# One-hot blocks as the stationary operand of the out sums, with a transpose before the gate products

**Trace summary.** One profiled execution on the slowest core, in us unless ns is written; L12 is line 12 of the kernel. 1 busy time (PEld: TensorE's weight loads), 2 busy tenths in 40 slices (PEclk: granted clock), 3 DMA queues, 4 the chain that ended last, 5 costly groups with the idle time before them and its releaser, 6 DMA issues.

```text
span 1425.7 us, 28192 instructions
## 1 busy us (share of the span) xinstructions
PE 1224.7 (86%) x7237; PEld 1011.4 (71%) x7237; DVE 650.1 (46%) x1479; ACT 567.1 (40%) x1490; POOL 848.4 (60%) x870
## 2 busy tenths in 40 slices
PE   2466779888889999558898999899999998999977
PEld 1344557666677777357898999899988876666755
DVE  5874323332535433424454555555533335453432
ACT  6222334333522333233444445555555553224312
POOL 4677777777767765677777777777776711100100
PEclk9986899999999999879999999999999999999979
DMA  6465576666769996567777878788843300100100
GB/s 185 135 208 185 196 228 222 213 220 225 231 200 366 303 289 226 177 217 234 248 243 229 253 247 266 246 259 260 259 145 93 105 13 19 37 28 10 38 19 17
DMA packets 120356, 259.98 MB, mean 182 GB/s; under 512 B 22402, under 2 KB 46856, under 8 KB 120200
## 3 DMA queue, kind: packets, MB, share of 16 engines
q1 hardware_dynamic: 81256, 153.84, 34.9%
q0 software_dynamic: 37632, 103.01, 21.7%
q10 hardware_dynamic: 1312, 1.31, 0.3%
HBM read 196.36 MB, written 61.74 MB: 181 GB/s over the span
## 4 chain that ended last, share of the span: by engine, by line
PE 51%; POOL 18%; issue 15%; DMA 6%; DVE 4%; ACT 3%; ACTq 2%; POOLq 2%; DVEq 0%; SPq 0%
PE low_banks L1207 13%; PE bank L1002 12%; POOL XROW L686 12%; PE low_banks L1236 6%; POOL rows_by_source L674 6%; PE low_banks L1002 6%; DMA XROW<-xn_rows,source_rows 4%; PE low_banks L1245 3%; PE bank L1097 3%; ACT rings L889 2%; PE bank L1160 2%; DMA rows_by_source<-rings,places_by_source 2%; POOLq L660 1%; ACTq L409 1%; DVE AGG_in L1389 1%
## 5 line engine op out<-in xcount | busy, mean ns | idle before, releaser
L674 POOL DMA_INDIRECT rows_by_source<-rings,places_by_source x392 | 404.7, 1032 | 157.1 <-issue 115.5
L686 POOL DMA_INDIRECT XROW<-xn_rows,source_rows x392 | 395.7, 1010 | 138.7 <-issue 106.5
L1207 PE MATMUL low_banks<-XROW,rings 128*128 x984 | 277.7, 431 | 67.5 <-ACT rings L850 35.6
L889 ACT ACTIVATE rings<-XROW,small 128x256 f32 x492 | 209.7, 496 | 257.0 <-POOLq L690 185.2
L1236 PE MATMUL low_banks<-rings 128*128 128x128 f32 x1968 | 245.9, 279 | 48.8 <-ACT rings L889 48.7
L1236 PEld LDWEIGHTS low_banks<-rings 128*128 128x128 f32 x1968 | 235.7, 195 | 58.0 <-issue 53.2
L848 ACT ACTIVATE rings<-low_banks x123 | 125.6, 1021 | 362.3 <-PE low_banks L1207 265.2
L1207 PEld LDWEIGHTS low_banks<-XROW,rings 128*128 128x128 f32 x984 | 198.2, 212 | 99.7 <-issue 71.7
L1245 PE MATMUL low_banks<-rings 128*128 128x128 f32 x1968 | 237.0, 277 | 0.0
L1245 PEld LDWEIGHTS low_banks<-rings 128*128 128x128 f32 x1968 | 229.5, 194 | 0.2 <-issue 0.2
L1487 DVE SCALAR_TENSOR_TENSOR rings<-rings,target_no 128x512 f32<-128x512 f32 x123 | 91.3, 744 | 130.6 <-PE low_banks L1207 125.2
(11 more groups left out here) (326 smaller groups left out, 1374.0 us busy)
## 6 DMA issues: line engine op xcount, KB each, us to landing
rings<-rows_by_source SPq DMA_DIRECT2D x123, 514.0 KB
rings<-edges_by_target SPq DMA_DIRECT2D x123, 512.0 KB, 5.2
rows_by_source<-rings,places_by_source POOLq DMA_INDIRECT x392, 4.4
XROW<-xn_rows,source_rows POOLq DMA_INDIRECT x392
xn_rows<-XROW SPq DMA_DIRECT2D x5, 640.0 KB, 8.9
x_plus_mix_rows<-AGG_in SPq DMA_DIRECT2D x5, 640.0 KB, 8.6
x_again<-x_plus_mix_rows SPq DMA_DIRECT2D x5, 640.0 KB, 4.4
AGG_in<-in_x SPq DMA_DIRECT2D x4, 640.0 KB, 8.1
```

Source lines behind the costliest of these rows:

```text
L674: gp.indirect_dma_start(row_dram[:, :], On(ap=ADDR[:, k:k + 1], axis=0), GST[q % 4][:, j, :], None).then_inc(s_sc[q % 4], 16)
L686: gp.indirect_dma_start(GATH[q % 4][:, j, :], None, xn_dram[:, :], On(ap=SRCI[:, k:k + 1], axis=0)).then_inc(s_ga[q % 4], 16)
L889: last = act.activation(GW_ROWS[i % 2][:, j, :], GATHF[:, ds(at, C)], ACT.Copy, scale=RELW[:, i % 4, j:j + 1])
L1207: last = mm(low[:, ds((slot + (j * C + 1)).with_bounds(min_val=j * C + 1, max_val=1025 + j * C), C - 1)], OHT[i % 2][:, j * P:(j + 1) * P] ...
```

**Old kernel.**

| | before |
|---|---|
| median of 3 runs | 1426.46 us (1415.36 to 1428.99) |
| profiled execution, its own time | 1427.47 us |
| its span | 1425.7 us |
| PE busy | 1224.7 us (86%) |
| PE weight loads busy | 1011.4 us (71%) |
| VectorE busy | 650.1 us (46%) |
| ScalarE busy | 567.1 us (40%) |
| GpSimd busy | 848.4 us (60%) |
| in sums (L1236), PE matmul busy | 245.9 us, x1968, mean 279 ns |
| out sums (L1245), PE matmul busy | 237.0 us, x1968, mean 277 ns |

**Task.**

```python
feat_in = h @ W_in + b_in
feat_out = h @ W_out + b_out
a_in = segment_sum(feat_in[src] * iw[:, None], dst, num_segments=N)
a_out = segment_sum(feat_out[dst] * ow[:, None], src, num_segments=N)
a = concatenate((a_in, a_out), axis=1)
xi = a @ W_x2i + b_x2i
hh = h @ W_h2h
# two gates from halves of xi and hh, then h = new + gate * (h - new)
```

**Modification.** An out-sum entry is computed as 128 nodes by 256 channels: each one-hot block (128 x 128) is loaded as weights and 256 columns of the returned rows pass through it, four matmuls for an entry where there were eight of 128 columns. The sums lie in AGG_out as rows, so VectorE adds into 256 contiguous columns. Ahead of its gate products each group is transposed by TensorE in three "turns" (four, four and two blocks of 128 x 128), and ScalarE copies them back over the same area. The turns of a group stand in the list of parts ahead of the gate products of the group before. The list has 55 parts in place of 40, spread over the same slots, and ScalarE takes a part four slots after TensorE's in place of six parts after it. `transposes`, called for a turn, was there already.

```diff
+def part_list():
+    def turns(g):
+        return [("turn", g, w) for w in range(3)]
+    parts = turns(0)
+    for g in range(NG):
+        parts += turns(g + 1) if g + 1 < NG else []
+        parts += [("gate", g, q) for q in range(8)]
+    return parts
...
-            products = -(-(8 * NG - made) // left)
+            products = -(-(len(PARTS) - made) // left)
...
-        AOUT = cut(F1, 0, KC, NP)
+        AOUT_ROWS = cut(F1, 0, NB, C)
+        AOUT = [cut(F1, g * GB * C, KC, GN) for g in range(NG)]
...
 # ScalarE
+                if kind == "turn":
+                    b = part_bank(n)
+                    if q == 0:
+                        last = part_bank(n + 2)
+                        after_turns([b, part_bank(n + 1), last], full[last].n + 1)
+                    full[b].want(act)
+                    if q < 2:
+                        act.activation(AOUT[g][:, q, 0:GN - P], bank[b][:, 0:GN - P], ACT.Copy).then_inc(free[b], 1)
+                    else:
+                        act.activation(AOUT[g][:, :, GN - P:GN], bank[b][:, 0:KC * P].rearrange("p (k n) -> p k n", k=KC),
+                                       ACT.Copy).then_inc(free[b], 1)
+                    return
...
-                for n in range(max(parts.start - PART_BANKS, 0), parts.stop - PART_BANKS):
+                for n in plan_2[i - 4][1] if i >= 4 else ():
                     gate_part(n)
...
 # TensorE
+                if kind == "turn":
+                    turned[g].append(transposes(lambda j: AOUT_ROWS[:, g * GB + j, :], q))
+                    return
+                if q == 0:
+                    taken(turned[g])
...
-                    for k in range(KC):
-                        for j in range(QC):
-                            last = mm(bank[2 + c % 2][:, k * P:(k + 1) * P], CROW[c % 4][:, j, k * P:(k + 1) * P], OHC[c % 2][:, j, :],
-                                      start=j == 0, stop=j == QC - 1)
+                    for j in range(QC):
+                        last = mm(bank[2 + c % 2][:, 0:C], OHC[c % 2][:, j, :], CROW[c % 4][:, j, 0:C],
+                                  start=j == 0, stop=j == QC - 1)
...
 # VectorE
-                    o = AOUT[:, :, ds(at1, P)]
-                    v.tensor_tensor(o, o, bank[2 + c % 2][:, 0:KC * P].rearrange("p (k n) -> p k n", k=KC), ALU.add).then_inc(s_ca, 1)
+                    o = F1[:, ds(at1, C)]
+                    v.tensor_tensor(o, o, bank[2 + c % 2][:, 0:C], ALU.add).then_inc(s_ca, 1)
```

More of the change, by code:

```diff
@@ L91, in entry_plan @@
             for i in range(ENT)]
+def part_list():
[6 more added lines that the diff above has]
+    return parts
+PARTS = part_list()
 def slot_plan():
@@ L102, in slot_plan @@
             left = ENT - s
-            products = -(-(8 * NG - made) // left)
+            products = -(-(len(PARTS) - made) // left)
         slots.append((range(done, upto), range(made, made + products)))
         done, made = upto, made + products
-    assert done == ENT and made == 8 * NG
+    assert done == ENT and made == len(PARTS)
     return slots
@@ L176, in gps_layer, with ysum @@
         VROW = cut(F1, 0, NB, KC, P + 1)
-        AOUT = cut(F1, 0, KC, NP)
+        AOUT_ROWS = cut(F1, 0, NB, C)
+        AOUT = [cut(F1, g * GB * C, KC, GN) for g in range(NG)]
         XMIX = cut(F0, 0, NB, C)
-        YSUM = [AOUT[:, 0], AOUT[:, 1], OG[:, 0], OG[:, 1]]
+        def ysum(m, g):
+            return AOUT[g][:, m, :] if m < 2 else OG[:, m - 2, g * GN:(g + 1) * GN]
         BC = [cut(RING, o, 2, QE) for o in (0, 2 * QE, 4 * QE)]
@@ L858, in part_bank, with after_turns @@
                 return 8 - PART_BANKS + n % PART_BANKS
+            def after_turns(banks, n):
+                act.wait_ge(s_full[banks[2]], n)
             def gate_part(n):
-                g, q = divmod(n, 8)
+                kind, g, q = PARTS[n]
+                if kind == "turn":
[10 more added lines that the diff above has]
+                    return
                 m, h = divmod((q + 4) % 8, 2)
@@ L871, in gate_part @@
                 full[b].want(act)
-                act.activation(YSUM[m][:, g * GN + h * HN:g * GN + (h + 1) * HN], bank[b][:, 0:HN], ACT.Copy).then_inc(free[b], 1)
-            for i, (outs, parts) in enumerate(slot_plan()):
+                act.activation(ysum(m, g)[:, h * HN:(h + 1) * HN], bank[b][:, 0:HN], ACT.Copy).then_inc(free[b], 1)
+            plan_2 = slot_plan()
+            for i, (outs, _) in enumerate(plan_2):
                 g = group_of(entry(act, 0, i))
@@ L896, in _ @@
                                    bias=entry_off[1][:, c:c + 1]).then_inc(s_key, 1)
-                for n in range(max(parts.start - PART_BANKS, 0), parts.stop - PART_BANKS):
+                for n in plan_2[i - 4][1] if i >= 4 else ():
                     gate_part(n)
-            for n in range(8 * NG - PART_BANKS, 8 * NG):
-                gate_part(n)
+            for _, parts in plan_2[ENT - 4:]:
+                for n in parts:
+                    gate_part(n)
             for b in range(8 - PART_BANKS, 8):
@@ L943, in gates @@
                         act.wait_ge(s_free[b], n)
-                    y = YSUM[m][:, g * GN:(g + 1) * GN]
+                    y = ysum(m, g)
                     if m < 2:
@@ L1216, in _ @@
             assert next(turn, "done") == "done" and next(more_lists, "done") == "done"
+            turned = [[] for _ in range(NG)]
             def gate_part(n):
-                g, q = divmod(n, 8)
+                kind, g, q = PARTS[n]
+                if kind == "turn":
[3 more added lines that the diff above has]
+                    taken(turned[g])
                 m, h = divmod((q + 4) % 8, 2)
                 seg = slice(g * GN + h * HN, g * GN + (h + 1) * HN)
-                pairs = [(WC[1][:, k, m * P:(m + 1) * P], AOUT[:, k, seg]) for k in range(KC)]
+                pairs = [(WC[1][:, k, m * P:(m + 1) * P], AOUT[g][:, k, h * HN:(h + 1) * HN]) for k in range(KC)]
                 if m < 2:
@@ L1740, in _ @@
                         onehots_out(c + 1)
-                    at1 = tile_at(entry(dve, 1, c), P)
+                    at1 = (tile_at(entry(dve, 1, c), P) << 1).with_bounds(min_val=0, max_val=(NB - 1) * C)
                     dve.wait_ge(s_cm, c + 1)
@@ L1744, in _ @@
                         dve.wait_ge(s_ca, c)
-                    o = AOUT[:, :, ds(at1, P)]
-                    v.tensor_tensor(o, o, bank[2 + c % 2][:, 0:KC * P].rearrange("p (k n) -> p k n", k=KC), ALU.add).then_inc(s_ca, 1)
+                    o = F1[:, ds(at1, C)]
+                    v.tensor_tensor(o, o, bank[2 + c % 2][:, 0:C], ALU.add).then_inc(s_ca, 1)
                 for n in parts:
-                    g, q = divmod(n, 8)
+                    kind, g, q = PARTS[n]
                     m, h = divmod((q + 4) % 8, 2)
                     b = 8 - PART_BANKS + n % PART_BANKS
-                    if q < 4:
+                    if kind == "gate" and q < 4:
                         full[b].want(dve)
-                        y = YSUM[m][:, g * GN + h * HN:g * GN + (h + 1) * HN]
+                        y = ysum(m, g)[:, h * HN:(h + 1) * HN]
                         v.tensor_tensor(y, y, bank[b][:, 0:HN], ALU.add).then_inc(free[b], 1)
```

**Outcome.** New time over old: 1.0112, so slower.

The kernel takes 1436.70 us (median of 4 runs, 1434.54 to 1438.97) where the kernel before took 1422.18 us in the 4 runs beside it: 1.0112 times as long, 95% interval 1.0073 to 1.0152. The profiled execution took 1437.96 us, its span is 1436.2 us, and that of before was 1425.7 us.

A forecast was written before the change was run, and what follows sets the result against it. TensorE was taken to bound the second pass only from 900 us on; about 3 us saved on out sums, 6 to 8 us of transposes and about 2 us of waiting gave +6, less perhaps 1: 1431 us, range 1417 to 1444.

The forecast's parts named there:

- rounding: Slots of the second pass: perhaps 1 us to be taken off the +6 us sum.
- The wait for the copies: First gate product waits until ScalarE has copied group 0's turns, behind a weighting of rows: about 2 us, once.
- The transposes: New TensorE work where TensorE bounds: 50 in all, 0.11 to 0.16 us each, 6 to 8 us.
- The out sums: Eight 256-column instructions per entry instead of sixteen of 128: 0.07 us less on some 47 entries after 900, about 3 us saved.
- The way to be faster that was named: Halved weight loads shorten early slots too, 0.07 us on all 123 entries, transposes hidden: 1418 us; faster by over 1%, 0.12.
- The way to be slower that was named: Banks stall TensorE every slot behind ScalarE's later copies, 0.5 us in 24 slots more: 1443 us; slower by over 1%, 0.15.

**Why the prediction was right on the price's sign and range, and short on its size.**

The forecast was 1431 us within 1417 to 1444, most likely within 1% of the kernel before. The kernel took 1436.7 us, inside the range but 1.0112 times before, just past 1%. (In 12 later runs the ratio was 1.0083, so the side of 1% is not settled.) By medians the cost was 14.5 us; the forecast had allowed some 5, 6 less 1 for rounding. That 1431 lies as near as it does is in part luck: it was counted from a median of 1426.46 us, 4.3 above that of the runs beside the changed kernel, and in the traces the last phase ran 3.8 us shorter, which no term held.

**The main cause.** Transposing the sums ahead of the gate products costs more than the wider matmuls give, and the largest piece is a wait. ScalarE copies the turns of a group in program order, four slots behind TensorE, and for group 0 that put a copy behind the weighting of an entry whose gathered rows had not come. TensorE stood still for 6.54 us at the first gate product, 1.14 us just before, and then ran that product at a granted clock of 0.50. With no turns at all the kernel took 1425.0 us, 1.0015 times the one before (0.9979 to 1.0052). With only the copies of the first six turns moved two slots forward it took 1428.9 us beside 1435.4 for the changed kernel, and the stretch from the first turn to the end of the pass fell from 135 us to 125 to 127. (In four earlier runs it took 1435.4 us, no gain by the time; the profiled one came to the stretch 7.2 us later than the changed kernel's, and its stretch was as short as stated.)

The growth of that stretch by 16.7 us comes apart as follows, in the changed kernel's trace:

| part | us | from |
|---|---|---|
| waits for ScalarE | 7.7 | 1.14 + 6.54 |
| granted clock of 0.50 after the wait | 2.4 | 4.40 - 2.16 for the product, 1.98 - 1.79 for the next in sum |
| 50 transposes | 5.5 | 0.11 each, eight in 0.88 |
| rest | 1.1 | not taken apart; in sums beside a wait, for one, took 1.86 in place of 1.79 (1050.47 to 1052.33) |

**The wait for the copies, the term that was mis-sized.** The prediction named the wait and put it at about 2 us, once. It named the weighting of rows ahead of the copy, but counted no wait of that weighting for its gathered rows; TensorE had been the limit in that stretch before. But turns are short: a slot with two of them takes about 2.5 us (1050.47 to 1052.98), where a slot with two gate products had taken 3.9 (1050.40 to 1054.34 before). The gathers, 1.25 us apart, brought an entry's rows in some 4.0 us (an estimate from 392 gathers for 123 entries). So TensorE ran ahead of the gathers there, and the copy inherited a wait for rows that TensorE's own next instruction did not need. The lower clock was in no term.

**The transposes** were put at 6 to 8 us and took about 5.5 (5.9 counted to the start of what follows each batch). That step held. The Trainium skill, in "TensorE: Matmul & The Clock Gate" (Part 4), says that a transpose by TensorE leaves its output in PSUM, so that a copy must follow (it speaks of VectorE; here ScalarE does it). This trace agrees, with copies of 0.36 to 0.58 us; what cost was where they stood in ScalarE's order rather than how long they took.

**The out sums** were to save 0.07 us on each of some 47 entries, 3 us. An entry went from 1.79 to 1.74 us, so the size for one entry was near. That the out sums as a whole ended earlier is not shown: counted from the start of the pass the gate work began at 427.8 us before, and at 425.2 and 431.0 us in two traces of the changed kernel. Nor did a gain reach the end: with the out sums put back to the former form and the transposes kept, TensorE waited 4.1 us in place of 7.7, and in both kernels the copy that ended the wait came behind a weighting of rows that had just been gathered. The Trainium skill, in the same page (Part 2), says that weight loads can be pulled ahead of running matmuls. The times are in line with that: sixteen instructions of 128 columns took 1.79 us and eight of 256, which move as many columns, 1.74, so half of the weight loads were worth 0.05 us.

**The way to be faster that was named**, fewer weight loads shortening the early slots too, did not happen. Counted from the start of the pass, the in sum numbered 66 (from 0) began at 316.0 us before and at 316.2 and 319.4 us in two traces of the changed kernel; gathers set the pace there. **The way to be slower that was named**, a stall in every slot, did not happen either: there were two waits, at the beginning.

Left open: the last phase was 255.5 to 255.8 us in all four traces with both the turns and the wider out sums, and 259.1 to 259.3 in the kernel before and in the two that lacked one of them. The work is the same; one group took 47.9 us at a granted clock of 0.93 before and 44.5 us at 1.00 in the changed kernel. Nearly all of that lies behind one wait of TensorE, 1.00 us in both: the next 36 matmul instructions took 9.95 us before (from 1287.00, granted clock 0.57 over 8 us of them) and 6.61 us in the changed kernel (from 1304.27, at 1.00). Why the clock fell in the one and not in the other was not tried. The 1.8 us that the gate stretch has over before without any turn was not pursued either.

**What to carry to other kernels.**

Where a copy is queued, in program order, behind work that waits for something else, its price is that other wait (here 6.54 us for a copy of 0.36), so read what the engine's earlier instruction waits for, not only how long it runs. Making the stretch ahead of such a wait faster can give nothing, if what ends the wait does not come sooner; one pair of traces here points that way (4.1 us of waits with the narrower sums, 7.7 with the wider) and does not prove it. When short work replaces long work in a slot, ask again which engine is the limit in that slot.

**What the runs showed of the hardware.**

After 6.5 us in which TensorE stood still, the next eight matmul instructions ran at a granted clock of 0.50 (1.2 GHz in place of 2.4) and took 4.40 us in place of 2.16. The changed kernel's busy time in these stretches, with the granted clock third from the right:

```profile
1046.00:1055.00 9.00, 7.80 (x69) 7.40 (x66) 3.16 (x6) 4.42 (x14) 6.87 (x8) 1.00 0.34 102
1055.00:1061.00 6.00, 0.00 (x0) 0.00 (x0) 0.42 (x1) 4.25 (x13) 4.69 (x5) 0.87 0.38 111
1061.50:1065.80 4.30, 4.30 (x8) 2.81 (x9) 0.49 (x1) 0.49 (x3) 3.38 (x4) 0.50 0.42 118
```

The same program reached the last in sum ahead of the gate work at 423.4 and at 429.2 us after the start of its pass in two traces, and its 12 runs on one chip spread over 16.6 us; a change of 6 us needs many runs, or the trace.
